# Second expert layer of a four-layer block: one shared group on GpSimd instead of two, row scaling and tile table spread over later shared groups, rank products first on TensorE

## The chip, the cores and the metric

One core of one Trainium2 chip runs the whole program in one launch. The metric is the device time of one execution in microseconds (us). The kernel before takes 1138.09 us, the median of 3 runs (1135.54 to 1146.15).

## The reference

A block of four layers over x of shape (32, 128, 128), that is 4096 rows of 128 numbers, all in f32: cross attention, a top-2 expert layer with 8 experts, cross attention again, and a top-1 expert layer with 16 experts and a shared expert. The change touches the last one:

```python
def _L1_ffn_ref(hidden_states, router_w, gate_up_proj, down_proj, shared_gate_w, shared_up_w, shared_down_w):
    B, S, H = (2, 256, 128)
    N, F, SF, K = (16, 128, 512, 1)
    b, s, h = hidden_states.shape
    hidden = hidden_states.reshape(-1, h)
    t = hidden.shape[0]
    logits = hidden @ router_w.T
    top_vals, top_idx = jax.lax.top_k(logits, K)
    scores = jnp.full_like(logits, -jnp.inf)
    scores = scores.at[jnp.arange(t)[:, None], top_idx].set(top_vals)
    scores = jax.nn.sigmoid(scores.astype(jnp.float32)).astype(hidden.dtype)
    routed_in = hidden[None, :, :] * scores.T[:, :, None]
    gate_up = jnp.einsum('nth,nhf->ntf', routed_in, gate_up_proj)
    gate, up = jnp.split(gate_up, 2, axis=-1)
    routed_out = jnp.einsum('ntf,nfh->nth', up * jax.nn.silu(gate), down_proj)
    expert_sum = routed_out.sum(axis=0)
    shared = jax.nn.silu(hidden @ shared_gate_w.T) * (hidden @ shared_up_w.T) @ shared_down_w.T
    return (shared + expert_sum).reshape(b, s, h)
...
x = x + _L0_xattn_ref(_layernorm(x, axis=-1), ctx_1024, ctx_1024, L0_xattn_Wq, L0_xattn_bq, L0_xattn_Wk, L0_xattn_bk, L0_xattn_Wv, L0_xattn_bv, L0_xattn_Wo, L0_xattn_bo)
x = x + _L0_ffn_ref(_layernorm(x, axis=-1), L0_ffn_gate_w, L0_ffn_gate_up_w, L0_ffn_down_w)
x = x + _L1_xattn_ref(_layernorm(x, axis=-1), ctx_1024, ctx_1024, mask_SxS2_ik0, L1_xattn_Wq, L1_xattn_bq, L1_xattn_Wk, L1_xattn_bk, L1_xattn_Wv, L1_xattn_bv, L1_xattn_Wo, L1_xattn_bo)
x = x + _L1_ffn_ref(_layernorm(x, axis=-1), L1_ffn_router_w, L1_ffn_gate_up_proj, L1_ffn_down_proj, L1_ffn_shared_gate_w, L1_ffn_shared_up_w, L1_ffn_shared_down_w)
```

## The kernel before, in words

There are 32 blocks (NB) of 128 rows. The program is written engine by engine, each engine's instructions in the order in which they stand, with semaphores between them. Names that matter: `x_res` holds the residual, `rows_all` the normalised rows of all blocks (row on the partition), `xT_all` the same rows transposed, `logits1` the router's results, `ps` the eight banks of PSUM, `sc` (as `r_scratch`) and `qT` (as `shared_h`) buffers used again. In the rows of the trace, `l_place` is `L1.place` and `l_weights_at` is `L1.weights_at`.

After the second attention, at about 973 us, the last layer runs in these steps.

1. **Routing.** VectorE (`route`, lines 1096 to 1187) finds the best expert of every row and makes a one-hot mask (copied to `hold_mask`, line 1136). TensorE multiplies it with a triangle and with ones (`ranks`, lines 1563 to 1568: the rank of a row within its block, and the totals). VectorE makes from these the place of every row in a list sorted by expert, each expert's part padded to a multiple of 128 rows (lines 1151 to 1170, `L1.place`). Then, still in `route`, it multiplies all rows of `rows_all` by the sigmoid weight, 8 blocks (SCALE) in each of four instructions (line 1179), and makes the table that tells which expert each of the 48 tiles belongs to (lines 1182 to 1187, `tiles_ready`).
2. **Placing.** GpSimd (`place_rows`, line 448) issues 32 indirect DMAs (line 455) that scatter the blocks of `rows_all` to `xrows1` in DRAM. Its first waits for `place_ready`, and every eighth for the next of the four scalings (`rows_scaled`).
3. **Shared expert.** It works on 8 groups of 4 blocks. Of a group, TensorE makes for each of 4 chunks a gate and an up product (`shared_up`, lines 1774 and 1775), ScalarE the silu of the gate (lines 832 and 836), and another engine the product of both (`shared_h`). After four chunks TensorE multiplies with the down weights (line 1788), and VectorE adds the result to `x_res` (`add_shared`, line 1349). For the first groups (POOLED, 2 of them), GpSimd makes the product of silu and up (line 585), since VectorE is busy with step 1; for that ScalarE also copies the up product to SBUF (line 834). For the others VectorE does (line 1358). TensorE writes the down products of groups 0 and 1 to banks 4 and 5. Groups 0 to 4 (EARLY is 5) run before the experts, groups 5 to 7 after them.
4. **Experts.** SyncE loads the sorted rows (line 336) once all 32 scatters have landed and the table stands. TensorE transposes two tiles, multiplies them with their experts' weights, which GpSimd copies together (lines 467 and 473), and with the down weights: 24 steps of 2 tiles (lines 1579, 1587, 1600). SyncE stores the results to `yrows1` (line 343).
5. **Back to the rows.** When all results are stored, GpSimd issues 32 indirect DMAs that gather them (line 592) to `y1`, VectorE adds them, four blocks at a time (line 1372), and SyncE stores `out` (line 390).

What sets the order around the change is on GpSimd: its products for the pooled groups stand ahead of `place_rows` in one queue.

```python
            for g in range(POOLED):
                for k in range(4):
                    pool.wait_ge(sh["act"], 4 * g + k + 1)
                    ...
                    nc.gpsimd.tensor_tensor(shared_h[:, k, :], shared_copy[:, k % 2, :], shared_gate[:, k % 2, :],
                                            ALU.mult).then_inc(sh["h"], 1)
            place_rows(L1, xrows1, rows_scaled)
```

On TensorE the first two gate and up pairs stand ahead of `ranks(L1)` (lines 1794 to 1796). On VectorE all of `route`, with the four scalings and the table, stands ahead of the first `add_shared`.

## Time and profile before

| what | before |
|---|---|
| median of 3 runs | 1138.09 us (1135.54 to 1146.15) |
| the profiled execution | 1144.93 us, of which the span on the core is 1143.1 us |
| busy: TensorE, VectorE, ScalarE, GpSimd | 1008.9, 620.2, 517.9, 576.8 us |
| shares of the chain that ended last | TensorE 71%, GpSimd 8%, VectorE 7%, issue 5%, ScalarE 4%, DMA 3% |
| mean granted clock of TensorE | 0.932 of full speed |

All times in rows are counted from the start of the span. PE is TensorE, DVE is VectorE, ACT is ScalarE, POOL is GpSimd, SP is SyncE; a q behind a name is its queue. In a row of a timeline the first number is the start, the second the duration (of the whole run of instructions where it ends in x and a count), and the bracket tells how long the engine was idle before it and what it waited for. TensorE's multiplications are recorded with two rows for each f32 product. The granted clock is a share of 2.4 GHz: 1.00, or 0.50 for 1.2 GHz.

### The profile page before, as it was taken

How to read it: one execution, taken by the hardware profiler on the slowest of the kernel's cores; microseconds unless marked ns; L12 is line 12 of the kernel's file. 1: busy time of each engine (PE TensorE's matmuls, PEld its weight loads, DVE VectorE, ACT ScalarE, POOL GpSimd, SP SyncE). 2: the span in 40 equal slices, each digit the busy share in tenths (PEclk: the TensorE clock that was granted, in tenths of full speed). 3: DMA queues.
4: the chain of work that ended last, by engine and by line, in shares of the span. 5: the costliest groups of instructions: out<-in, count | busy, mean ns of one | idle time of the engine just before them, and what ended most of it. 6: DMA issues, size and time to landing. Idle time of an engine off the chain costs nothing.

```text
span 1143.1 us, 25044 instructions
## 1 busy us (share of the span) xinstructions
PE 1008.9 (88%) x7952; PEld 771.9 (68%) x7952; DVE 620.2 (54%) x1395; ACT 517.9 (45%) x1076; POOL 576.8 (50%) x723
## 2 busy tenths in 40 slices
PE   6999999999999995499999973599999997995993
PEld 5677777777777764499999971366666665465862
DVE  4556676667666673122222223589999974831223
ACT  2555555555555551144444421256666664421530
POOL 0222334342525334455555535578888752575656
PEclk9999999999999995699999985599999997997997
DMA  9611222121212222111111111400000000012424
GB/s 339 225 45 45 67 74 62 53 60 46 62 44 62 74 77 67 54 48 48 46 48 46 48 29 28 155 22 28 28 28 28 24 11 10 5 51 69 137 69 117
DMA packets 97744, 73.61 MB, mean 64 GB/s; under 512 B 8288, under 2 KB 92512, under 8 KB 97312
## 3 DMA queue, kind: packets, MB, share of 16 engines
q1 hardware_dynamic: 91552, 60.39, 17.2%
q0 software_dynamic: 6144, 12.60, 3.8%
q8 instruction: 28, 0.46, 0.2%
q14 instruction: 20, 0.16, 0.0%
HBM read 30.49 MB, written 38.27 MB: 60 GB/s over the span
## 4 chain that ended last, share of the span: by engine, by line
PE 71%; POOL 8%; DVE 7%; issue 5%; ACT 4%; DMA 3%; DVEq 1%; SPq 1%; POOLq 0%; ACTq 0%
PE ps L1587 14%; PE ps L1600 7%; PE ps L1672 6%; PE ps L1391 6%; PE ps L1408 5%; PE ps L1419 5%; PE ps L1428 4%; PE ps L1454 4%; PE ps L1678 3%; PE ps L1396 3%; POOL xrows L455 3%; POOL ew L592 3%; PE ps L1660 2%; ACT pT L728 2%; PE ps L1657 2%
## 5 line engine op out<-in xcount | busy, mean ns | idle before, releaser
L409 POOL TENSOR_TENSOR sc<-sc,rinv 128x616 f32<-128x616 f32 x64 | 76.4, 1213 | 223.3 <-DVE rinv L952 223.3
L1197 DVE TENSOR_TENSOR kbd<-ps,qT 128x512 f32<-128x512 f32 (+1 forms) x96 | 60.0, 625 | 214.6 <-PE ps L1587 207.3
L1587 PE MATMUL ps<-qT,rows_all 128*128 128x128 f32 x1344 | 172.5, 281 | 2.3 <-ACT qT L687 1.7
L1587 PEld LDWEIGHTS ps<-qT,rows_all 128*128 128x128 f32 x1344 | 161.7, 196 | 7.8 <-ACT qT L687 6.7
L467 POOL COPY rows_all<-ew 128x1024 f32 (+1 forms) x120 | 92.8, 785 | 113.9 <-PE ps L1587 104.5
L627 ACT COPY pT<-ps 77x512 f32<-77x512 f32 x128 | 71.4, 582 | 116.8 <-PE ps L1419 116.7
L1600 PE MATMUL ps<-rows_all,kbd 128*128 128x128 f32 x672 | 91.3, 276 | 0.1
L728 ACT COPY pT<-ps 77x512 f32<-77x512 f32 x128 | 71.0, 578 | 43.9 <-PE ps L1672 43.1
L1672 PE MATMUL ps<-ident,sc 128*77 128x128 f32 x512 | 81.2, 294 | 10.5 <-POOL sc L519 10.0
L1428 PEld LDWEIGHTS ps<-pT,vv 77*64 77x64 f32 x1024 | 55.2, 139 | 47.5 <-issue 25.5
L519 POOL TENSOR_TENSOR sc<-sc,rinv 128x616 f32<-128x616 f32 x64 | 76.7, 1218 | 16.6 <-DVE rinv L1260 16.4
L1600 PEld LDWEIGHTS ps<-rows_all,kbd 128*128 128x128 f32 x672 | 83.0, 193 | 0.5 <-DVE kbd L1197 0.3
L534 POOL DMA_INDIRECT oT<-yrows,pair_place x64 | 64.7, 1012 | 35.4 <-POOL pair_place L527 25.1
L1419 PE MATMUL ps<-ident,sc 128*77 128x128 f32 x512 | 76.8, 283 | 5.4 <-POOL sc L409 5.4
L1428 PE MATMUL ps<-pT,vv 77*64 77x128 f32 x1024 | 78.9, 287 | 0.0
L693 ACT ACTIVATE qT<-ps 128x512 f32<-128x512 f32 (+1 forms) x96 | 52.2, 544 | 57.1 <-PE ps L1587 57.1
L1672 PEld LDWEIGHTS ps<-ident,sc 128*77 128x77 f32 x512 | 59.0, 154 | 27.1 <-issue 24.5
L1408 PE MATMUL ps<-kbd,xT 128*128 128x462 f32 (+1 forms) x192 | 75.3, 514 | 0.0
L421 POOL DMA_INDIRECT xrows<-rows_all,l_place x64 | 63.4, 991 | 22.8 <-issue 17.1
L1454 PEld LDWEIGHTS ps<-w,oT 128*128 128x128 f32 x512 | 62.4, 196 | 14.7 <-issue 13.8
L1391 PE MATMUL ps<-cpair,qT 128*128 128x154 f32 x512 | 72.1, 300 | 0.0
L1419 PEld LDWEIGHTS ps<-ident,sc 128*77 128x77 f32 x512 | 58.1, 149 | 19.6 <-issue 16.6
(210 smaller groups left out, 1957.1 us busy)
## 6 DMA issues: line engine op xcount, KB each, us to landing
yrows<-zeros SPq DMA_DIRECT2D x16, 1088.0 KB, 5.6
ew<-in_ew SPq DMA_DIRECT2D x1, 6144.0 KB, 18.2
sc<-xrows SPq DMA_DIRECT2D x72, 64.0 KB, 1.8
yrows<-sc SPq DMA_DIRECT2D x72, 64.0 KB, 1.5
rows_all<-xf SPq DMA_DIRECT2D x32, 128.0 KB
xrows<-zeros SPq DMA_DIRECT2D x1, 3072.0 KB, 15.6
ew<-in_ew SPq DMA_DIRECT2D x1, 3072.0 KB, 10.3
sc<-xrows SPq DMA_DIRECT2D x12, 256.0 KB, 2.9
```

The lines of the kernel that those rows point to most:

```text
L409: nc.gpsimd.tensor_tensor(p, p, rinv[:, s, k * HALF_HEADS:(k + 1) * HALF_HEADS].unsqueeze(2) .broadcast_to([P, HALF_HEADS, SK]), ALU.mult) ...
L467: last = nc.gpsimd.tensor_copy(step_in[:, n % 2, k * 2 * L.width:(k + 1) * 2 * L.width], weights[:, bass.ds(at[k], 2 * L.width)])
L519: nc.gpsimd.tensor_tensor(p, p, rinv[:, s, :].rearrange("p (j r) -> p j r", j=4)[:, :, 2 * k:2 * k + 2].unsqueeze(3) .broadcast_to([P, 4, ...
L728: nc.scalar.copy(dst, src).then_inc(done, 1)
L1391: mm = nc.tensor.matmul(ps[:, bank, o:o + 2 * SK], qk_w[:, (h % 2 * C0 + h // 2) * D:(h % 2 * C0 + h // 2 + 1) * D], cpair[:, :], start=Tr ...
L1408: mm = nc.tensor.matmul(ps[:, n, 0:hi - lo], xhT[:, s * P:(s + 1) * P], ckeys[:, s, lo:hi], start=True, stop=True)
L1419: mm = nc.tensor.transpose(ps[0:SK, TB + g % 2, k * P:(k + 1) * P], sc[:, s, h * SK:(h + 1) * SK], ident[:, :])
L1428: mm = nc.tensor.matmul(ps[lo:lo + 64, 5 + g // 2, o:o + P], vv[:, s, h * DK0:(h + 1) * DK0], pT[:, g, k * P:(k + 1) * P], start=True, sto ...
L1454: mm = nc.tensor.matmul(ps[:, 7, 0:D], oT[:, c, :], wo0[:, c * D:(c + 1) * D], start=c == 0, stop=c == C0 - 1)
L1587: mm = nc.tensor.matmul(ps[:, bank, o:o + P], step_in[:, s, at:at + P], xgT[:, s, k * P:(k + 1) * P], start=True, stop=True)
L1600: mm = nc.tensor.matmul(ps[:, 6 + s, k * D:(k + 1) * D], hT[:, s, o:o + P], step_down[:, n, at:at + D], start=c == 0, stop=c == chunks - 1)
L1672: mm = nc.tensor.transpose(ps[0:SK, TB1 + g % 2, k * P:(k + 1) * P], sc[:, s, h * SK:(h + 1) * SK], ident[:, :])
```

## The change

- POOLED goes from 2 to 1: GpSimd makes the products of shared group 0 alone (4 instead of 8), and VectorE those of group 1. Group 1 now also has its down product in bank 4, behind a wait for the `add_shared` of group 0, and ScalarE no longer copies its up products.
- TensorE runs `ranks(L1)` behind the first gate and up pair, not behind the second.
- `route` is cut to what the places need. The sigmoid weight (two short instructions) is made while the rank products are waited for. Of the four scalings the first stands right behind the places; `scale_rows(1)` to `(3)` stand in the middle of shared groups 1 to 3 (ahead of chunk 2), and the tile table in the middle of group 4.
- `place_ready` is raised by the copy that writes the places, and the short copy that stood behind it is gone.
- The last additions (`final`) of groups 0 to 5 stand ahead of the last `add_shared`, in group 7, and no longer behind it.

```diff
-POOLED = 2
+POOLED = 1
@@ VectorE, route
+                nc.vector.tensor_copy(hold_mask[:, 0:n].rearrange("p (b e) -> p b e", e=NE1), mask).then_inc(L1.mask_ready, 1)
+                dve.wait_ge(top_exp, 1)
+                then(nc.vector.tensor_scalar(scale, scale, 1.0, None, ALU.add))
+                then(nc.vector.reciprocal(scale, scale))
                 dve.wait_ge(L1.rank_ready, 2)
...
-                then(nc.vector.tensor_copy(L.place[:, 0:m], at))
-                nc.vector.tensor_copy(ne_small[:, 0, 0:1], at[:, 0:1]).then_inc(L.place_ready, 1)
-                    for n in range(0, NB, SCALE):
-                        rows = rows_all[:, n:n + SCALE, :]
-                        nc.vector.tensor_tensor(rows, rows, scale[:, n:n + SCALE].unsqueeze(2).broadcast_to([P, SCALE, D]),
-                                                ALU.mult).then_inc(rows_scaled, 1)
...
+                nc.vector.tensor_copy(L1.place[:, 0:NB], at).then_inc(L1.place_ready, 1)
+
+            def scale_rows(g):
+                n = g * SCALE
+                rows = rows_all[:, n:n + SCALE, :]
+                nc.vector.tensor_tensor(rows, rows, scale[:, n:n + SCALE].unsqueeze(2).broadcast_to([P, SCALE, D]),
+                                        ALU.mult).then_inc(rows_scaled, 1)
+
+            def tile_table1():
+                nt = L1.tiles
+                end = ne_small[:, 2, 0:NE1]
+                past_end = r_scratch[:, 0:nt * NE1].rearrange("p (j e) -> p j e", e=NE1)
+                expert = r_scratch[:, 1024:1024 + nt]
+                dve.drain()
+                nc.vector.tensor_tensor(past_end, iota[:, 0:nt].unsqueeze(2).broadcast_to([P, nt, NE1]),
+                                        end.unsqueeze(1).broadcast_to([P, nt, NE1]), ALU.is_ge)
+                dve.drain()
+                nc.vector.tensor_reduce(expert, past_end, AX_X, ALU.add)
+                dve.drain()
+                nc.vector.tensor_scalar(L1.weights_at[:, :], expert, float(NE1 - 1), float(3 * L1.width), ALU.min, ALU.mult
+                                        ).then_inc(L1.tiles_ready, 1)
@@ VectorE, shared groups
-            route(L1, logits1[:, :, :], ne_small[:, 3, 0:NE1])
+            route(logits1[:, :, :], ne_small[:, 3, 0:NE1])
+            scale_rows(0)
...
             def shared(g):
                 for k in range(4):
                     s = k % 2
+                    if isinstance(g, int) and g < EARLY and k == 2:
+                        if g < NB // SCALE:
+                            scale_rows(g)
+                        else:
+                            tile_table1()
                     dve.wait_ge(sh["act"], 4 * g + k + 1)
...
+                if isinstance(g, int) and g == NB // GROUP - 1:
+                    for done in range(g - 1):
+                        final(done)
                 add_shared(g)
 
-            for g in range(POOLED):
-                add_shared(g, 4 + g)
-            with dve.Fori(POOLED, EARLY) as g:
+            add_shared(0)
+            for g in range(1, EARLY):
                 shared(g)
             experts(L1)
-            with dve.Fori(EARLY, NB // GROUP) as g:
+            with dve.Fori(EARLY, NB // GROUP - 1) as g:
                 shared(g)
-            for g in range(NB // GROUP):
...
+            shared(NB // GROUP - 1)
+            for g in range(NB // GROUP - 2, NB // GROUP):
+                final(g)
@@ TensorE
             shared_up(0, 0, first=True)
+            ranks(L1)
             shared_up(0, 1, first=True)
-            ranks(L1)
```

How the instructions stand, first on TensorE at the start of the layer. Before: two gate and up pairs (lines 1774 and 1775), then the two rank products, then the third pair.

```order
L1774 MATMUL ps<-w,ew 128x512 [waits c_rl_moved,c_xt_kept,ld_moe1]
L1775 MATMUL ps<-w,ew 128x512
L1774 MATMUL ps<-w,ew 128x512
L1775 MATMUL ps<-w,ew 128x512
L1567 MATMUL ps<-hold_mask,consts 128x512 [waits l1_mask_ready]
L1568 MATMUL ps<-hold_mask,ones 128x512
```

Changed (the line numbers are those of the changed kernel, five lower):

```order
L1769 MATMUL ps<-w,ew 128x512 [waits c_rl_moved,c_xt_kept,ld_moe1]
L1770 MATMUL ps<-w,ew 128x512
L1562 MATMUL ps<-hold_mask,consts 128x512 [waits l1_mask_ready]
L1563 MATMUL ps<-hold_mask,ones 128x512
L1769 MATMUL ps<-w,ew 128x512
L1770 MATMUL ps<-w,ew 128x512
```

The rank products have moved ahead of one pair.

On VectorE, from the places to the first work of the shared groups. Before: places (`l_place`), the sigmoid weight (`rt_small`), four scalings of `rows_all`, the tile table, then the two additions for the groups of GpSimd.

```order
L1169 CAST l_place<-rt_small 128x32 [waits l1_route_step]
L1170 COPY ne_small<-rt_small 128x1 [waits l1_route_step]
L1175 TENSOR_SCALAR rt_small<-rt_small 128x32 [waits top_exp]
L1176 RECIPROCAL rt_small<-rt_small 128x32 [waits l1_route_step]
L1179 TENSOR_TENSOR rows_all<-rows_all,rt_small 128x1024 [waits l1_route_step]
L1179 TENSOR_TENSOR rows_all<-rows_all,rt_small 128x1024 x3
L1183 TENSOR_TENSOR sc<-consts,ne_small 128x768
L1186 TENSOR_REDUCE sc<-sc 128x48 [waits l1_route_step]
L1187 TENSOR_SCALAR l_weights_at<-sc 128x48 [waits l1_route_step]
L1349 TENSOR_TENSOR x_res<-ps,x_res 128x512 [waits sh_down] x2
```

Changed: one scaling (line 1154 there), the addition of group 0 (line 1333), and then group 1 with a scaling between its chunks (line 1354).

```order
L1148 CAST l_place<-rt_small 128x32 [waits l1_route_step]
L1154 TENSOR_TENSOR rows_all<-rows_all,rt_small 128x1024
L1333 TENSOR_TENSOR x_res<-ps,x_res 128x512 [waits sh_down]
L1354 TENSOR_TENSOR qT<-ps,shared_gate 128x512 [waits sh_down,sh_up,sh_act]
L1354 TENSOR_TENSOR qT<-ps,shared_gate 128x512 [waits sh_up,sh_act]
L1154 TENSOR_TENSOR rows_all<-rows_all,rt_small 128x1024
L1354 TENSOR_TENSOR qT<-ps,shared_gate 128x512 [waits sh_up,sh_act] x2
L1333 TENSOR_TENSOR x_res<-ps,x_res 128x512 [waits sh_down]
```

Between the places and the first addition stands one scaling where there were four and the table.

## Rows read from the trace of the kernel before

**Rows 1.** Chain that ended last, from 973 us: start, us, what.

```profile
998.95 1.61 POOL xrows L455
...
1038.76 2.25 DMA xrows<-rows_all,l_place
1041.03 2.66 DMA sc<-xrows
...
1097.11 0.99 POOL ew L592
...
1136.25 3.47 DMA ew<-yrows,l_place
```

**Rows 2.** Timeline of GpSimd, last layer.

```profile
977.63 1.27 POOL L585 TENSOR_TENSOR qT<-shared_copy,shared_gate 128x512 f32<-128x512 f32 x1 [7.80 <-ACT shared_copy L834]
...
982.78 1.27 POOL L585 TENSOR_TENSOR qT<-shared_copy,shared_gate 128x512 f32<-128x512 f32 x1 [2.17 <-ACT shared_copy L834]
984.50 1.26 POOL L585 TENSOR_TENSOR qT<-shared_copy,shared_gate 128x512 f32<-128x512 f32 x1 [0.45 <-ACT shared_copy L834]
...
997.10 1.68 POOL L585 TENSOR_TENSOR qT<-shared_copy,shared_gate 128x512 f32<-128x512 f32 x1 [0.53 <-ACT shared_copy L834]
...
1127.14 1.32 POOL L592 DMA_INDIRECT ew<-yrows,l_place  x1 [0.30 <-issue]
```

**Rows 3.** Timeline of VectorE, last layer.

```profile
976.91 0.43 DVE L1136 COPY hold_mask<-sc 128x512 f32<-128x512 f32 x1
980.40 1.89 DVE L1153 TENSOR_TENSOR_SCAN sc<-ones,ps 128x32 f32<-128x32 f32 x16 [3.06 <-PE ps L1568]
...
983.04 1.03 DVE L1157 TENSOR_SCALAR rt_int<-sc 128x16 int32<-128x16 f32 x1
...
984.54 1.24 DVE L1160 TENSOR_TENSOR ne_small<-ne_small 128x16 f32<-128x16 f32 x1
...
989.14 0.15 DVE L1170 COPY ne_small<-rt_small 128x1 f32<-128x1 f32 x1
...
997.58 2.02 DVE L1183 TENSOR_TENSOR sc<-consts,ne_small 128x768 f32<-128x768 f32 x1
...
1016.69 0.69 DVE L1358 TENSOR_TENSOR qT<-ps,shared_gate 128x512 f32<-128x512 f32 x1 [1.06 <-PE ps L1775]
...
1027.17 0.69 DVE L1358 TENSOR_TENSOR qT<-ps,shared_gate 128x512 f32<-128x512 f32 x1 [1.06 <-PE ps L1775]
...
1126.96 3.78 DVE L1372 TENSOR_TENSOR x_res<-x_res,ew 128x512 f32<-128x512 f32 x6
```

**Rows 4.** Timeline of TensorE, last layer.

```profile
976.74 1.05 PE L1774 MATMUL ps<-w,ew 128*128 128x512 f32 x2
...
978.48 1.02 PE L1567 MATMUL ps<-hold_mask,consts 128*128 128x512 f32 x2
...
1029.63 3.84 PE L1788 MATMUL ps<-ew,qT 128*128 128x128 f32 x32 [0.85 <-DVE qT L1358]
1043.82 0.66 PE L1579 MATMUL ps<-ident,sc 128*128 128x128 f32 x2 [10.35 <-DMA sc<-xrows]
1044.99 2.08 PE L1587 MATMUL ps<-qT,rows_all 128*128 128x128 f32 x8 [0.52 <-ACT qT L687]
...
1053.21 1.16 PE L1587 MATMUL ps<-qT,rows_all 128*128 128x128 f32 x8
...
1055.13 1.15 PE L1587 MATMUL ps<-qT,rows_all 128*128 128x128 f32 x8
```

**Rows 5.** The scalings' line 1179: duration ns min/median/max, first and last start.

```profile
L1179 DVE TENSOR_TENSOR rows_all<-rows_all,rt_small x4: 1225/2286/2289, 989.8 to 995.4; 128x1024 f32<-128x1024 f32 x4
```

**Rows 6.** Stages: length, busy us (count) of PE, PEld, DVE, ACT, POOL, granted clock, DMA share, GB/s.

```profile
955.00:961.00 6.00, 4.92 (x50) 3.41 (x46) 1.86 (x8) 3.16 (x9) 3.00 (x3) 0.89 0.02 4
1038.00:1052.00 14.00, 7.21 (x31) 6.43 (x32) 0.85 (x2) 2.26 (x6) 6.26 (x18) 0.51 0.22 66
```

**Rows 7.** The gathers' line 592: from issue to landing.

```profile
DMA to landing us min/median/max: 2.4/2.5/4.5
```

100 lines of the change are left out of this document (33 added, 67 removed).

## The prediction

> **What bounds the kernel now.** I read first the chain of work that ended last, cut to the last layer, since the change touches nothing before it. From 998.95 us on the chain doesn't run through arithmetic but through GpSimd's queue: 32 scatters, the first at 998.95, the last issued at 1038.76 and landed at 1041.0; then SyncE's load of the sorted rows; then the experts; then 32 gathers, from 1097.11 to 1136.25, and the last one's landing [rows 1]. So the last layer is two rows of 32 issues at one pace, with the experts between them, and what starts a row of issues earlier moves the end.
>
> Next I asked on the timeline of GpSimd what the first scatter waited for. GpSimd's eighth product of the pooled groups starts at 997.10 and takes 1.68 [rows 2], so it ends at 998.78, and the scatter follows 0.17 later. On the timeline of VectorE the places stood at 989.29 (989.14 + 0.15) [rows 3], and the first scaling of eight blocks takes 1.2 to 2.3 us [rows 5]: from about 991.5 the scatter would have been free to go. The last product for the pooled groups ends it, not the routing. And the timeline of TensorE shows the experts' first transpose at 1043.82, after 10.35 us of idle time behind the last down product of the early shared groups (1029.63 + 3.84 = 1033.47), waiting for the load [rows 4]. TensorE therefore has 10.35 us of room, and the scatters' row alone holds the experts up.
>
> **The start of the scatters: -9.2 us.** I follow three engines to it.
>
> TensorE: today a gate and up pair starts at 976.74 and the rank products at 978.48 [rows 4]. Ranks now come first, but need the mask, which VectorE has ready at 976.91 + 0.43 = 977.34 [rows 3]. So they start at 977.4, 1.1 earlier, and VectorE's scan, which follows their start by 980.40 - 978.48 = 1.92 [rows 3, 4], starts at 979.3. TensorE idles some 0.5 us ahead of them, in a stretch in which it has just come to full clock. The two rank products take 1.74 (978.48 - 976.74 is what a pair takes), so the second pair slips from 976.74 to about 979.1.
>
> GpSimd: its first product, at 977.63, is fed by the first pair and stays. The second would follow its pair by 2.6 as today and start at about 981.7; the third, a pair later (1.7), at 983.4; the fourth waits for chunk two's buffers and ends at about 986.8. Now that is the last. GpSimd is then free, 12 us earlier than today.
>
> VectorE: from the scan to the places it takes 989.29 - 980.40 = 8.89 today. Two short operations in it are stretched: 1.03 at 983.04 and 1.24 at 984.54, and both end when a product of GpSimd ends (982.78 + 1.27, 984.50 + 1.26) [rows 2, 3]. In the new order three operations meet a product (about 0.8, 1.1 and 0.4 us of waiting against 0.9 and 1.1 today): +0.4. The copy behind the places goes: -0.2. The places stand at 979.3 + 9.1 = 988.4. The weight's two short operations fit the wait for the ranks (3.06 idle today [rows 3]). Then one scaling. Its shortest is 1.23, its median 2.29, and GpSimd multiplied all that time [rows 5, 2]; now GpSimd waits, so I take 1.2. The first scatter goes at 988.4 + 1.2 + 0.17 = 989.8 instead of 998.95: -9.2. With the median of 2.29 it would be -8.1.
>
> **The scatters' own pace: +0.3 us.** The row takes 1038.76 - 998.95 = 39.81 today [rows 1]. It now runs beside three scalings and the table, all VectorE operations with both inputs in SBUF. Do they slow an issue down? The nearest row: six additions of that kind fill 1126.96 to 1130.74, and of the three gathers issued in there one took 1.32 where the first of all took 0.99 [rows 3, 2, 1]. So 0.3 for 3.8 us of such work. Four operations of together about 4.6 us: +0.3; from below 0, from above their full length, +4.6.
> The Trainium skill (SBUF — State Buffer, section "Who interferes with whom") says that a VectorE operation with two SBUF inputs keeps a GpSimd operation out that reads SBUF, while descriptors are starved by the two-port modes; the stretched operations above are what it describes. Taken at its strictest, it gives the +4.6, which is the second rival below; the additions beside the gathers speak for its milder reading.
>
> Are the scalings in time? Scatter 8 is due 8 x 1.26 = 10.1 after the first, at 1000; scaling 1 stands in group 1 at about 993. The shared groups repeat every 1027.17 - 1016.69 = 10.48 [rows 3], scatters every 10.1 per eight, so the other two have 6 us of room as well. The table, at about 1025, is due when all has landed, at 1032.
>
> **Does TensorE become the bound? 0 us.** GpSimd's last product ends at 986.8; the down product of group 0 starts there. Four more groups of at most 10.48: the last down product starts by 1028.8, ends by 1032.7, and its addition by 1033.4. The scalings stand ahead of chunk 2, where VectorE has 1.06 idle today [rows 3]. A scaling of 1.2 delays that product by 0.2, and TensorE, which is a pair ahead, doesn't feel it; the table (2.0 for its long operation while GpSimd worked, and two short ones [rows 3]) costs group 4 about 1 us on VectorE and little behind it. The experts are ready at 989.8 + 39.8 + 0.3 + 5.06 = 1035.0, where 5.06 is today's way from the last issue to the first transpose (1043.82 - 1038.76) [rows 1, 4]. The scatters still decide, by about 2 us.
>
> **The clock at the joint: -0.7 us.** Today TensorE's granted clock is 0.51 over 1038 to 1052 [rows 6], so half speed, behind the idle time. Three steps there take 1053.21 - 1044.99 = 8.22; at full clock a step is 1.92 (1055.13 - 1053.21) [rows 4], three are 5.8. The cold start costs 2.4. After the change TensorE idles about 2.3 us and not 10.35. But over 955 to 961 its mean is 0.89, so it fell in there although TensorE was busy for 4.92 of the 6 us [rows 6]: short gaps can do it too, and the experts' first steps have gaps. I expect it to fall for a shorter time: 0.7 of the 2.4 comes back. Bounds 0 and -2.4.
>
> **The tail: -0.7 us.** GpSimd's gathers keep their pace. The last landed 3.47 after its issue, the median is 2.5 [rows 1, 7]; today's stores of the output start only after the additions from 1126.96 and run beside it. Now five of six additions stand ahead of that, at about 1122 in today's count, and their stores are over sooner. I take 0.7 of the 1.0. The last `add_shared` waits behind the sixth addition for a gather that lands some 3 us later, but TensorE has nothing behind it and the last two gathers come later still. Bounds +0.4 (a second meeting as at 1127.14) and -1.0.
>
> **The sum.** -9.2 + 0.3 - 0.7 - 0.7 = -10.3. The profiled execution takes 1144.93, which becomes 1134.6. The median of the runs is 1138.09, 6.8 lower, and no row puts that difference into the last layer; taken off there, it gives 1127.8. That is 0.9% faster. About 1% (11.4 us) is what a measurement of this kernel can tell from no change, and the runs of before alone spread over 10.6 us.
>
> **Rivals.**
> First, the joint stays warm. TensorE's gap is short enough for the clock to stay up, all 2.4 come back instead of 0.7, and the tail gives its whole 1.0: 1125.8. For it: the gap shrinks from 10.35 to 2.3. Against it: the fall before 961, without any long gap.
> Second, GpSimd is shut out. Each scaling and the table hold an issue up for their full length: +4.6 for +0.3, and the first scaling takes 2.3: -9.2 + 1.1 + 4.6 - 0.7 - 0.4 = -4.6, so 1133.5. For it: short VectorE operations did wait for whole products of GpSimd [rows 2, 3]. Against it: three gathers beside the additions, only one of them longer.
> Third, TensorE's clock goes the other way, slower than before. With ranks first there is a gap at 977, just when the clock has risen. If it falls back and stays at half speed in the shared groups, a group takes up to 10 us more. The margin to the scatters is 2 us and the gain 9, so it decides from about one group at half clock, and with two groups the experts start at about 1053: 9 us later than today, 1147. For it: the fall between 955 and 961 [rows 6]. Against it: the first pair, which raises it, stays as it is, and then TensorE idles half a microsecond.
> Fourth, the change gives less than it says, since the places come later. VectorE's chain meets GpSimd's products in other spots than I laid out; if every short operation met a whole one (three by 1.3), places stand at about 990.5 and the sum is -8: 1130. This is within the forecast's own range.
>
> **How the numbers follow.** Forecast with the fourth (1125.5 to 1131) 0.62; first rival 0.18; second 0.14; third 0.06. The terms' own bounds reach from -12.6 (0 for the pace, -2.4, -1.0) to -3.1 (first scaling slow, +4.6, 0, +0.4), so 1125.5 to 1135.0; the upper end needs all of them bad at once, and the lower one has the spread of the runs below it, which I put at 3 us. I give 1122.5 to 1134.0. Faster by over 1% means below 1126.7: most of the first rival (0.15) and a third of the forecast (0.22), together 0.37; slower only the third, 0.06 with the whole of it; within 1% the rest, 0.57.
>
> **What would show it right or wrong.** In the changed profile: rank products at 977.4 and the scan at 979.3; four products of GpSimd, the last ending at 986.8; the first scatter at 989.8 and the last issue near 1029.9; scalings of about 1.2 in groups 1 to 3; first transpose of the experts at 1035, with some 2 us of idle time before it, waiting for the load and not for the last shared group; last gather issued at about 1126. A scatter of over 1.3 beside a scaling speaks for the second rival; a granted clock of 1.00 over the joint for the first; below 1.00 between 978 and 1030 for the third. I would be wrong if the chain ran through TensorE between 990 and 1035, or if GpSimd waited for `rows_scaled` in the middle of its row.

## The result, and the profile after

| | before | after |
|---|---|---|
| median of 20 runs each | 1144.14 us (1135.54 to 1146.32) | 1134.54 us (1127.78 to 1138.1) |
| profiled execution, its span | 1144.93, 1143.1 us | 1134.08, 1132.3 us |
| mean granted clock of TensorE | 0.932 | 0.934 |

The ratio after to before is 0.9918, with a 95% interval of 0.9900 to 0.9935: 0.8% faster. The forecast of 1127.8 was 6.7 us too low, and 1134.54 lies 0.54 above its range.

The instructions ahead of the last layer are the same in both kernels, and yet that layer starts at another time in every trace. So I count from T, the start of `route`'s first VectorE instruction: 973.08 before, 970.36 after. From T to the end of the span it is 170.02 before and 161.94 after. The change is worth 8.08 us there, and the other 2.72 of the 10.8 between the two spans lie ahead of it. (In microseconds the interval of the ratio is 7.4 to 11.4, so the runs alone can't tell 8.1 from 10.3; the rows can.)

The chain that ended last, after (start, us, what), answers to [rows 1]:

```profile
988.34 1.09 POOL xrows L455
...
1028.56 2.25 DMA xrows<-rows_all,l_place
1030.83 2.66 DMA sc<-xrows
...
1086.89 1.00 POOL ew L592
...
1125.66 2.46 DMA ew<-yrows,l_place
```

It still runs through the two rows of 32 issues. The first scatter is at T + 17.98 and was at T + 25.87: 7.89 earlier. The rows take 1028.56 - 988.34 = 40.22 (39.81 before) and 1125.66 - 1086.89 = 38.77 (39.14 before); the last landing takes 2.46 and took 3.47.

GpSimd's timeline after, for [rows 2]:

```profile
974.93 1.26 POOL L585 TENSOR_TENSOR qT<-shared_copy,shared_gate 128x512 f32<-128x512 f32 x1 [7.82 <-ACT shared_copy L834]
979.58 1.27 POOL L585 TENSOR_TENSOR qT<-shared_copy,shared_gate 128x512 f32<-128x512 f32 x1 [3.38 <-ACT shared_copy L834]
981.29 1.26 POOL L585 TENSOR_TENSOR qT<-shared_copy,shared_gate 128x512 f32<-128x512 f32 x1 [0.45 <-ACT shared_copy L834]
983.58 1.27 POOL L585 TENSOR_TENSOR qT<-shared_copy,shared_gate 128x512 f32<-128x512 f32 x1 [1.03 <-ACT shared_copy L834]
988.34 1.09 POOL L455 DMA_INDIRECT xrows<-rows_all,l_place  x1 [3.49 <-DVE rows_all L1154]
...
1002.38 1.29 POOL L455 DMA_INDIRECT xrows<-rows_all,l_place  x1 [0.30 <-issue]
```

There are four products, the last ends at 984.85, and then GpSimd idles for 3.49 us and waits for the first scaling. The releaser of the first scatter is now VectorE. VectorE's timeline after, for [rows 3]:

```profile
974.19 0.43 DVE L1125 COPY hold_mask<-sc 128x512 f32<-128x512 f32 x1
...
977.26 1.89 DVE L1134 TENSOR_TENSOR_SCAN sc<-ones,ps 128x32 f32<-128x32 f32 x16 [2.17 <-PE ps L1563]
...
979.91 0.97 DVE L1138 TENSOR_SCALAR rt_int<-sc 128x16 int32<-128x16 f32 x1
...
981.34 1.24 DVE L1141 TENSOR_TENSOR ne_small<-ne_small 128x16 f32<-128x16 f32 x1
...
984.28 1.12 DVE L1146 TENSOR_TENSOR sc<-sc 128x512 f32<-128x512 f32 x1
...
986.16 0.18 DVE L1148 CAST l_place<-rt_small 128x32 int32<-128x32 f32 x1
986.25 1.22 DVE L1154 TENSOR_TENSOR rows_all<-rows_all,rt_small 128x1024 f32<-128x1024 f32 x1
...
1001.62 1.22 DVE L1154 TENSOR_TENSOR rows_all<-rows_all,rt_small 128x1024 f32<-128x1024 f32 x1
...
1022.68 0.96 DVE L1164 TENSOR_TENSOR sc<-consts,ne_small 128x768 f32<-128x768 f32 x1
```

Three operations are stretched by a product, as laid out ahead (0.97, 1.24, 1.12), and the way from scan to places is 986.34 - 977.26 = 9.08. The scaling takes 1.22 with GpSimd waiting; in [rows 5] three of four took about 2.3 beside its products. It ends at 987.47, and the scatter comes at 988.34, 0.87 later.

TensorE's timeline after, for [rows 4]:

```profile
974.67 1.63 PE L1562 MATMUL ps<-hold_mask,consts 128*128 128x512 f32 x2 [0.44 <-DVE hold_mask L1125]
976.14 1.02 PE L1563 MATMUL ps<-hold_mask,ones 128*128 128x512 f32 x2
...
1026.24 3.84 PE L1783 MATMUL ps<-ew,qT 128*128 128x128 f32 x32 [1.03 <-DVE qT L1354]
1033.62 0.57 PE L1574 MATMUL ps<-ident,sc 128*128 128x128 f32 x2 [3.54 <-DMA sc<-xrows]
1034.70 2.08 PE L1582 MATMUL ps<-qT,rows_all 128*128 128x128 f32 x8 [0.52 <-ACT qT L687]
...
1042.47 1.16 PE L1582 MATMUL ps<-qT,rows_all 128*128 128x128 f32 x8
```

The idle time ahead of the experts has shrunk from 10.35 to 3.54, and the load still ends it. The first three steps take 1042.47 - 1034.70 = 7.77 (8.22 before). Stages after, for [rows 6], with the same columns:

```profile
970.00:975.00 5.00, 4.19 (x6) 1.50 (x6) 4.40 (x9) 2.88 (x5) 0.07 (x1) 0.50 0.00 0
975.00:980.00 5.00, 5.00 (x11) 2.09 (x11) 2.76 (x19) 1.41 (x3) 1.61 (x2) 0.93 0.01 2
...
1034.00:1041.00 7.00, 6.02 (x28) 5.43 (x28) 0.85 (x2) 1.98 (x6) 3.32 (x12) 0.53 0.13 40
1041.00:1048.00 7.00, 6.88 (x56) 6.18 (x54) 1.70 (x4) 4.40 (x12) 3.90 (x14) 1.00 0.31 84
```

The rank product at 974.67 starts at half clock (0.50, so 1.2 GHz) and takes 1.63 where the next one takes 1.02; the clock rises to 1.00 at T + 5.3, and before it rose at T + 3.7. The experts' first steps run at half clock too. And the gathers' landing, for [rows 7]:

```profile
DMA to landing us min/median/max: 2.4/2.5/3.9
```

The whole difference between the two traces, from T:

| term | forecast | measured |
|---|---|---|
| first scatter | -9.2 | -7.89 |
| row of scatters | +0.3 | +0.41 |
| last issue to the experts' first transpose | 0 | 0 (5.06 twice) |
| experts: first steps | -0.7 | -0.45 |
| experts: later steps, and the step into them | 0 | +0.43 |
| row of gathers | 0 | -0.37 |
| last gather to last addition | -0.7 with the row below | -1.00 |
| last addition to the end of the span | | +0.79 |
| sum | -10.3 | -8.08 |

### The profile page after: what moved, and what is told of

Its sections match the earlier page's. It is cut to its first block, busy times and chain, and to the rows that moved or that the text cites. A ratio compares the mean times of both kernels' runs of the same rounds, so it can differ in the third digit from the quotient of the medians.

```text
span 1132.3 us, 25029 instructions
## 1 busy us (share of the span) xinstructions
PE 1005.4 (89%) x7952; PEld 768.7 (68%) x7952; DVE 618.6 (55%) x1398; ACT 515.4 (46%) x1072; POOL 568.7 (50%) x719
## 4 chain that ended last, share of the span: by engine, by line
PE 66%; DVE 10%; POOL 8%; issue 6%; ACT 4%; DMA 3%; POOLq 1%; DVEq 1%; SPq 1%; ACTq 0%
PE ps L1582 13%; PE ps L1595 6%; PE ps L1386 6%; PE ps L1667 5%; PE ps L1403 5%; PE ps L1414 5%; PE ps L1423 4%; PE ps L1449 4%; PE ps L1391 3%; PE ps L1673 3%; POOL xrows L455 3%; POOL ew L592 3%; PE ps L1655 2%; ACT pT L728 2%; PE ps L1652 1%
## 5 line engine op out<-in xcount | busy, mean ns | idle before, releaser
L693 ACT ACTIVATE qT<-ps 128x512 f32<-128x512 f32 (+1 forms) x96 | 52.2, 544 | 58.4 <-PE ps L1582 58.3
L1449 PEld LDWEIGHTS ps<-w,oT 128*128 128x128 f32 x512 | 62.4, 196 | 14.6 <-issue 13.8
L1386 PE MATMUL ps<-cpair,qT 128*128 128x154 f32 x512 | 69.7, 294 | 0.0
## 6 DMA issues: line engine op xcount, KB each, us to landing
ew<-in_ew SPq DMA_DIRECT2D x1, 3072.0 KB, 10.3
```

Of the source, the lines that this page charges most:

```text
L1386: mm = nc.tensor.matmul(ps[:, bank, o:o + 2 * SK], qk_w[:, (h % 2 * C0 + h // 2) * D:(h % 2 * C0 + h // 2 + 1) * D], cpair[:, :], start=Tr ...
L1449: mm = nc.tensor.matmul(ps[:, 7, 0:D], oT[:, c, :], wo0[:, c * D:(c + 1) * D], start=c == 0, stop=c == C0 - 1)
```

## Experiments

Each kernel is the changed one with a single edit, unless it says otherwise. The text on record beside each says what it was to tell. Results of all twelve stand in one table, counted from T, with the ratio to runs of the kernel before that were made beside them; "idle" is TensorE's idle time ahead of the experts' first transpose, "experts" the time from their first product to the first product of shared group 5.

| kernel | scan | first scatter | row | first transpose | idle | experts | T to end | median, ratio to before (95%) |
|---|---|---|---|---|---|---|---|---|
| before | 7.32 | 25.87 | 39.81 | 70.74 | 10.35 | 48.52 | 170.02 | 1144.14 |
| after | 6.90 | 17.98 | 40.22 | 63.26 | 3.54 | 48.60 | 161.94 | 1134.54, 0.9918 (0.9900 to 0.9935) |
| after_again | 6.72 | 17.78 | 40.22 | 62.99 | 3.47 | 48.68 | 161.88 | 1135.11, 0.9906 (0.9872 to 0.9939) |
| u1_all_upfront | 6.40 | 17.47 | 40.28 | 65.80 | 0.79 | 46.24 | 162.03 | 1136.52, 0.9934 (0.9899 to 0.9969) |
| u2_two_groups | 6.39 | 25.73 | 40.65 | 71.39 | 11.06 | 48.80 | 170.36 | 1144.7, 1.0019 (0.9984 to 1.0053) |
| u3_ranks_second | 8.38 | 19.02 | 41.27 | 65.32 | 6.04 | 47.96 | 163.52 | 1138.17, 0.9965 (0.9940 to 0.9990) |
| u4_additions_last | 6.40 | 17.46 | 40.23 | 62.68 | 3.47 | 48.16 | 161.25 | 1136.13, 0.9939 (0.9909 to 0.9969) |
| f1_fill_joint | 7.09 | 18.16 | 40.23 | 64.06 | 0.69 | 46.33 | 160.37 | 1134.6, 0.9924 (0.9895 to 0.9953) |
| f2_fill_start | 6.40 | 17.47 | 40.24 | 62.73 | 3.51 | 48.02 | 160.98 | 1132.45, 0.9918 (0.9879 to 0.9957) |
| f3_small_first | 6.40 | 16.67 | 41.02 | 62.82 | 3.61 | 48.12 | 161.25 | 1134.98, 0.9917 (0.9882 to 0.9952) |
| f4_all_three | 8.79 | 19.30 | 41.02 | 65.42 | 0 | 46.43 | 161.83 | 1134.22, 0.9918 (0.9886 to 0.9949) |
| g1_warm_second | 7.37 | 18.01 | 41.28 | 64.16 | 2.42 | 48.91 | 163.08 | 1134.87, 0.9917 (0.9878 to 0.9956) |
| g2_warm_first | 7.37 | 18.43 | 40.22 | 63.73 | 0 | 46.49 | 160.18 | 1131.78, 0.9886 (0.9854 to 0.9919) |
| h1_double_scaling | 6.75 | 17.83 | 41.26 | 64.06 | 2.62 | 46.32 | 160.42 | one run, 1133.34 |

The medians can't tell most of these kernels apart: the intervals of their ratios are 6 to 9 us wide. The rows can: a stage counted from T repeats within some tenths where its instructions are unchanged and TensorE's clock is the same. The scan shows it. Where the clock rises by T + 4.1 and ranks stand behind the first pair, it comes at 6.39 to 6.40; with a rise at T + 5.0 at 6.72 and 6.75, at T + 5.3 at 6.90, at T + 5.7 at 7.09.

### Which part of the change carries the gain

All scalings and the table at once, behind the places:

```diff
-            scale_rows(0)
+            for k in range(NB // SCALE):
+                scale_rows(k)
+            tile_table1()
@@ shared(g): no scale_rows(g) or tile_table1() ahead of chunk 2
```

> The changed kernel with the spreading undone: all four scalings and the tile table stand again behind the places, ahead of the shared groups. T is the start of the routing's first VectorE instruction; in the changed kernel the first scatter starts at T+18.0 and the experts' first transpose at T+63.3. Theory (GpSimd's queue decided, the spreading only protects TensorE): first scatter unmoved at T+18.0; VectorE comes to the first addition some 4.4 us later, the five shared groups end as much later, and TensorE's idle time of 3.5 us ahead of the experts is used up, so the first transpose comes 1 to 2 us later: total 0 to 2 us over the changed kernel. Rival (the spreading gave the gain): first scatter back by 5 us or more, total 5 us or more over the changed kernel.

The scatters start no later than after the change (17.47 against 17.98, and the half microsecond is the clock's rise) and their row is as long. What spreading saves is further on: VectorE's additions and products come later, and the shared groups end 5.3 us later. TensorE around the joint, its timeline in this kernel:

```profile
1034.64 3.84 PE L1780 MATMUL ps<-ew,qT 128*128 128x128 f32 x32 [0.85 <-DVE qT L1351]
1039.27 0.44 PE L1571 MATMUL ps<-ident,sc 128*128 128x128 f32 x2 [0.79 <-DVE x_res L1335]
1040.22 1.16 PE L1579 MATMUL ps<-qT,rows_all 128*128 128x128 f32 x8 [0.52 <-ACT qT L687]
...
1045.74 1.16 PE L1579 MATMUL ps<-qT,rows_all 128*128 128x128 f32 x8
```

The first transpose waits for VectorE's addition and no longer for the load; it comes 2.5 us later. But TensorE stops only for 0.79 us, its clock stays at 1.00 over the joint, the first product takes 1.16 instead of 2.08, and the experts take 46.24 instead of 48.60. The two cancel: 162.03 against 161.94. Spreading gains 2.5 us of early start and pays 2.4 of cold clock.

Two pooled groups again, the rest of the change kept:

```diff
-POOLED = 1
+POOLED = 2
-            add_shared(0)
-            for g in range(1, EARLY):
+            add_shared(0, 4)
+            scale_rows(1)
+            add_shared(1, 5)
+            for g in range(2, EARLY):
```

> The changed kernel with two pooled groups again, everything else kept: GpSimd makes 8 products ahead of the scatters. Theory: the first scatter follows the eighth product; without three scalings beside them the products are shorter than before (1.3 instead of up to 2.3), so it starts at T+23 to T+24 and not at T+18.0, and the total is 5 to 6 us over the changed kernel, 3 to 4 under the kernel before. Rival (scalings ahead of the scatters were the wait): first scatter at T+18, total within 1 us of the changed kernel.

Nothing of the gain is left: 170.36, a little more than before. GpSimd's timeline in this kernel:

```profile
985.84 1.27 POOL L585 TENSOR_TENSOR qT<-shared_copy,shared_gate 128x512 f32<-128x512 f32 x1 [1.02 <-ACT shared_copy L834]
991.15 1.27 POOL L585 TENSOR_TENSOR qT<-shared_copy,shared_gate 128x512 f32<-128x512 f32 x1 [4.04 <-PE ps L1785]
...
997.43 1.26 POOL L585 TENSOR_TENSOR qT<-shared_copy,shared_gate 128x512 f32<-128x512 f32 x1 [1.00 <-ACT shared_copy L834]
998.87 1.09 POOL L455 DMA_INDIRECT xrows<-rows_all,l_place  x1 [0.18 <-issue]
```

The products are short (1.27, where two of the last ones before took 1.68), but before each GpSimd waits 0.5 to 4 us for ScalarE or TensorE. The second group is paced by that chain and not by its own 1.27, so faster products don't end it earlier. The gain hangs on GpSimd's queue: the scatters must not stand behind the second group, and while they do, the rest of the change gives nothing. (The text on record expected 5 to 6 us over the changed kernel; it is 8.4.)

Ranks behind the second pair, as before:

```diff
             shared_up(0, 0, first=True)
-            ranks(L1)
             shared_up(0, 1, first=True)
+            ranks(L1)
```

> The changed kernel with the rank products behind the second pair again. The prediction's step says: 1.1 us later for the scan, first scatter at T+18.9, total 0.9 us over the changed kernel. Rival: the gap that ranks first make, and a clock that is still at half speed, eat most of it: the scan starts at most 0.5 us later than the changed kernel's T+6.9, and the first scatter is within 0.3 us of T+18.0.

Scan at 8.38 instead of 6.90, the end 1.58 later than after the change. The clock stayed low until T + 5.7 here, as in f1_fill_joint below, which has ranks first: against that kernel the scan is 1.29 later and the first scatter 0.86. So the order alone is worth about 0.9 us at the first scatter, near the 1.1 of the prediction. The row is 1.05 longer than after the change, since two issues start 0.42 and 0.37 behind the start of a scaling and take 1.64 and 1.67 instead of 0.96; that is where the scalings happen to fall, and the section on scalings below tells how it works.

The additions at the end again:

```diff
-                if isinstance(g, int) and g == NB // GROUP - 1:
-                    for done in range(g - 1):
-                        final(done)
...
-            for g in range(NB // GROUP - 2, NB // GROUP):
+            for g in range(NB // GROUP):
                 final(g)
```

> The changed kernel with all eight last additions behind the last shared addition again. Prediction's step: the stores of the output run beside the last gathers again, one gather is stretched by 0.3 to 0.4, the last one lands 3.5 us after its issue and not 2.5, total 1.0 to 1.4 us over the changed kernel. Rival: from the last landing to the end of the span is then shorter (3.4 us, not 4.1), so the gain is given back and the total is within 0.5 us.

The last addition comes 3.18 after the last gather's issue (2.49 after the change), but the span then ends 3.43 later and not 4.15. So 0.7 is gained at the landing and given back at the end: this edit is worth nothing that I can tell. In both traces the last store is issued right behind the last addition; SyncE's wait for that store takes 1.9 in both and ends 2.3 behind the addition. The difference comes after it, when the engines meet at the end of the program: there SyncE waits 0.9 for the others after the change, and 0.2 in this kernel and before. What keeps them is open.

### Where the rest of the forecast went

Multiplications into banks that nobody reads then fill TensorE's gap ahead of the experts; no result is used. That holds for all the fillings below.

```diff
+            def fill(n, bank):
+                for k in range(n):
+                    nc.tensor.matmul(ps[:, bank, 0:2 * P], ident[:, :], consts[:, :], start=True, stop=True)
...
             shared(EARLY - 1, last=True)
+            fill(8, 7)
```

> The changed kernel with eight extra TensorE products (128x256, constants, into a bank that nobody reads) behind the last early shared group, 3.4 us of work in the 3.5 us of idle time ahead of the experts. Theory (the cold start costs 2.4 us, as the kernel with all scalings ahead showed without such idle time): the granted clock stays at 1.00 over the joint, the first three expert steps take 5.5 to 5.9 us and not 7.8, first product to shared group 5 takes 46.3 and not 48.6, and from T (start of the routing) to the end it is 159.6 and not 161.9. Rival (the clock falls anyway in the gaps of the first steps): steps of 2.97 as before, nothing gained.

The clock stays at 1.00 over the joint, and the experts take 46.33 instead of 48.60: 2.3 back, which is what [rows 4] had given as the price of the cold start (2.4). The end is 1.6 earlier and not 2.3: the first scatter was 0.2 later, and the way from the last issue to the first transpose was 5.67 against 5.06, because the last scatter landed 2.88 behind its issue and not 2.25. One trace doesn't tell whether the filling has to do with that.

Three such multiplications ahead of the last transposes of the attention part, to have the clock up when the layer starts:

```diff
+            for k in range(3):
+                nc.tensor.matmul(ps[:, 0, 0:2 * P], ident[:, :], consts[:, :], start=True, stop=True)
             turn_rows1(PAIRS + 3)
```

> The changed kernel with three such extra products ahead of the last transposes of the attention layer, where TensorE idles 2.4 us at half clock. Theory (the half clock, not the order, decides how early the ranks come): the clock is at 1.00 when the rank products start, the scan starts at T+6.2 to T+6.4 and not T+6.9, the first scatter at T+17.3 to T+17.5. Rival (the clock rises by itself late enough to miss them whatever TensorE does in that gap): scan at T+6.9.

Too little to raise it at will: the clock was at 0.50 from T - 13.8 to T + 3.3, against T - 11.7 to T + 5.3 after the change. Scan at 6.40, but u1_all_upfront, u4_additions_last and f3_small_first have that without a filling. So the 0.5 us is a matter of when the clock happens to rise, not of this edit.

A smaller first scaling, of the two blocks that the first two scatters read:

```diff
-                    if scaled is not None and n % SCALE == 0:
-                        pool.wait_ge(scaled, n // SCALE + 1)
+                    if n == 0:
+                        pool.wait_ge(scaled, 1)
+                    if n == 2 or n % SCALE == 0 and n:
+                        pool.wait_ge(scaled, n // SCALE + 2)
...
-            scale_rows(0)
+            scale_rows(0, 0, 2)
+            scale_rows(0, 2, SCALE)
```

> The changed kernel with the first scaling cut in two, blocks 0 and 1 first, and the scatters waiting for that part alone. Theory (VectorE's chain, not GpSimd, now ends the wait for the first scatter, plus 0.85 us in which GpSimd wakes up): the two blocks take 0.35 and not 1.22, so the first scatter starts 0.8 to 0.9 earlier behind the places, at T+17.1, and everything behind it as much, T to the end 161.1. Rival (issuing is bound elsewhere, the start moves and the row grows by as much): row of scatters 41 and not 40.2.

The first scatter is 0.8 earlier (16.67 against 17.47 in kernels with the same scan), and the row 0.8 longer: nothing gained. GpSimd's timeline in this kernel:

```profile
989.72 1.09 POOL L457 DMA_INDIRECT xrows<-rows_all,l_place  x1 [2.69 <-DVE rows_all L1156]
...
993.66 1.75 POOL L457 DMA_INDIRECT xrows<-rows_all,l_place  x1 [0.30 <-issue]
```

and VectorE's:

```profile
988.43 1.29 DVE L1156 TENSOR_TENSOR rows_all<-rows_all,rt_small 128x256 f32<-128x256 f32 x2
...
993.36 1.21 DVE L1156 TENSOR_TENSOR rows_all<-rows_all,rt_small 128x1024 f32<-128x1024 f32 x1
```

The issue at 993.66 falls 0.30 behind the start of a scaling (993.36 to 994.57) and takes 1.75 instead of 0.96. In the changed kernel the scaling runs from 991.18 to 992.39; the issue at 991.01 had started before it and took its usual 0.96, and the next, at 992.28, started 0.11 ahead of its end and lost nothing.

All three together:

> All three together. If they add: clock at 1.00 over the joint, first scatter at T+16.3 to T+16.6, T to the end 158 to 158.8, 3 to 4 us under the changed kernel and 11 to 12 under the kernel before (ratio about 0.989). If TensorE becomes the bound at the joint, because the scatters are done earlier and the extra products stand in its queue, at least 1 us of that is missing, and the first transpose waits for the last shared addition or follows the extra products directly.

The joint gives its 2.2 (46.43), but the start loses more than f3_small_first gains: scan at 8.79. TensorE's timeline at the start of the layer in this kernel:

```profile
973.61 1.02 PE L1779 MATMUL ps<-w,ew 128*128 128x512 f32 x2
977.82 1.72 PE L1565 MATMUL ps<-hold_mask,consts 128*128 128x512 f32 x2 [3.19 <-DVE hold_mask L1127]
979.34 1.91 PE L1566 MATMUL ps<-hold_mask,ones 128*128 128x512 f32 x2
```

and VectorE's:

```profile
976.39 1.37 DVE L1127 COPY hold_mask<-sc 128x512 f32<-128x512 f32 x1
```

Here the clock came up ahead of the layer, the first pair took half as long, TensorE idled 3.19 us for the mask, and the clock fell back to 0.50 from T + 5.6 to T + 9.1. The rank products took 1.72 and 1.91 for 1.0 each. The scan is 1.89 later than after the change, from two causes of equal size. The mask was ready 0.94 later, since its copy took 1.37 and not 0.43, and from the start of the rank products to the scan it took 3.54 and not 2.59. The second is the third rival's mechanism, in small: 1 us (1.6 against full clock), not 18. The first is what the next two kernels show alone.

So the clock has to be held up on both sides of the wait for the mask. Fillings in all gaps of the attention part's tail, at the wait for the mask, and at the joint, with ranks second and first:

```diff
@@ g1_warm_second: fillings of one to five in the gaps from the last head's attention on
             shared_up(0, 0, first=True)
-            ranks(L1)
             shared_up(0, 1, first=True)
+            fill(1, 6)
+            ranks(L1)
...
+            fill(8, 7)
@@ g2_warm_first: the same fillings, but
             shared_up(0, 0, first=True)
+            fill(5, 6)
             ranks(L1)
             shared_up(0, 1, first=True)
...
+            fill(8, 7)
```

> The changed kernel with extra TensorE products (constants, into a bank nobody reads) in the gaps of the attention layer's last block, and eight at the joint, and with ranks behind the second pair again. Theory (the half clock from T-13 to T+4 comes from these gaps; at full clock two pairs fit into the wait for the mask, so ranks lose nothing by standing second): clock 1.00 from T-13 to T+60, scan at T+6.2 to T+6.4, first scatter at T+17.0 to T+17.5, the joint warm, T to the end 159 to 160, and the last block of attention 2 to 3 us shorter (from the last smax to T: 19 instead of 21.5). Rival (the extra products stand in the way, or the clock falls whatever TensorE does): T to the end 161 or more, or a later T.

> The same with ranks behind the first pair, as in the changed kernel, and five extra products between that pair and the ranks, so that TensorE isn't idle while it waits for the mask. Theory (in the kernel with all three edits the clock rose early and then fell in a gap of 3.2 us ahead of the ranks): with the gap filled the rank products run at full clock, scan at T+6.2 to T+6.4, T to the end as in the kernel with ranks second, within 0.5 us, since GpSimd's second product comes later but the places don't. Rival (the order matters even at full clock): the two differ by 1 us or more.

In both the clock is 1.00 from the start of the layer to the joint, and still the scan comes at 7.37, later than after the change. What went wrong is on VectorE. GpSimd's first product in g2_warm_first:

```profile
977.06 1.30 POOL L585 TENSOR_TENSOR qT<-shared_copy,shared_gate 128x512 f32<-128x512 f32 x1 [6.22 <-ACT shared_copy L834]
```

and VectorE's copy of the mask in the same trace:

```profile
977.26 1.38 DVE L1125 COPY hold_mask<-sc 128x512 f32<-128x512 f32 x1
```

The copy takes 0.43 in the changed kernel and 1.38 here (1.38 in g1_warm_second too, and 1.37 in f4_all_three), since at full clock GpSimd's product starts 0.9 us earlier (T + 3.64, not + 4.57), 0.20 ahead of the copy, and holds it up until 978.36 (977.06 + 1.30). The ranks wait for the mask. What the clock gives at the start, this collision takes. (The Trainium skill, SBUF — State Buffer, section "Who interferes with whom", says that a VectorE copy may enter a two-port mode, and that whoever issues first then keeps the shared ports for its whole instruction and the other is blocked; these two rows agree.)

The joint is what g2_warm_first gains: experts 46.49, T to end 160.18, the lowest of all, and 1131.78 us, 1.1% below before. Against the changed kernel that is 1.7 us in the rows; the two ratios overlap, so the runs don't prove it. In g1_warm_second the same filling did not hold the clock: the shared groups ended earlier (T + 58.3, against T + 60.2) and the row was 1.06 longer, so 2.42 us of idle time were left behind the filling. The clock fell at T + 64.5 (2.4 GHz to 1.2), and 2.4 us were lost there.

### What a scaling costs the scatters

The scalings 1 to 3 each get a second operation of the same size and kind ahead of it, whose result is not used:

```diff
+                            n = g * SCALE
+                            nc.vector.tensor_tensor(r_scratch[:, 1100:1100 + SCALE * D].rearrange("p (b d) -> p b d", d=D),
+                                                    rows_all[:, n:n + SCALE, :], rows_all[:, n:n + SCALE, :], ALU.mult)
                             scale_rows(g)
```

> The changed kernel with a second VectorE operation of the scalings' shape (both inputs in SBUF, its result unused) ahead of each of scalings 1 to 3: 3.7 us more of such work beside the scatters. My reading (an issue waits at most for the operation in progress when it starts, and only once): the row of scatters takes 40.2 to 41.5 us. Second rival (an operation shuts issues out for its length): 43 us or more. The shared groups end up to 1.5 us later, the experts' first transpose stays 5.06 us behind the last scatter.

The row takes 41.26, 1.04 more. Two issues are held up for 0.95 each. GpSimd's timeline:

```profile
1003.08 1.91 POOL L455 DMA_INDIRECT xrows<-rows_all,l_place  x1 [0.31 <-issue]
1005.29 0.96 POOL L455 DMA_INDIRECT xrows<-rows_all,l_place  x1 [0.30 <-issue]
```

and VectorE's:

```profile
1002.94 1.22 DVE L1348 TENSOR_TENSOR sc<-rows_all 128x1024 f32<-128x1024 f32 x1
1004.07 1.22 DVE L1154 TENSOR_TENSOR rows_all<-rows_all,rt_small 128x1024 f32<-128x1024 f32 x1
```

The issue starts 0.14 behind the first operation and is held until that one ends (1002.94 + 1.22 = 1004.16; the issue has lost 0.95 of the 1.08 left). The second operation follows without a gap and costs nothing more. So an issue waits once, for the operation that runs when it starts, and loses what is left of it less about 0.13. In the changed kernel that gives 0.33 at 1002.38 (scaling until 1002.84), 0.33 at 1012.82 and 0.27 at 1023.25 (table), 0.93 in all; the row is only 0.41 longer because the first issue is 0.52 shorter than before (1.09 against 1.61). Those 0.52 are the same stall: in the trace of before the table's operation ran until 999.60 (997.58 + 2.02), 0.65 behind the start of the first issue at 998.95. The second rival (full length, +4.6) is refuted, and so is a price by length of operation: it goes by how much is left of it when the issue starts.

### The same kernel again

> The changed kernel itself once more, beside the three above on the same chip. Both theories: ratio to the kernel before 0.990 to 0.9935, first scatter at T+17.5 to T+18.0, T to the end 161 to 162; T itself anywhere between 965 and 974, as in the kernels so far, which share every instruction ahead of it.

161.88 from T, against 161.94: the layer repeats within 0.1 as a whole, and within 0.3 at every stage of the table. T itself was 964.12 against 970.36, 6.2 us apart with the same program, and over all kernels it lies between 964.12 and 973.47. T goes with TensorE's clock far ahead of the layer, where the instructions are the same: from 670 to 760 us its mean is 0.72 in the run with T at 964.12, 0.66 in the one with 970.36, and 0.64 before, with 973.08. What makes the clock differ from run to run no kernel here tests.

## Why the prediction was wrong

**The step that failed is the last one, from the sum to the median.** The sum was -10.3, and on the profiled execution it gave 1134.6; that execution's counterpart took 1134.08, which is in part luck, as the next paragraph shows. The text then took off the 6.8 us by which the median of three runs lay below the profiled execution and forecast 1127.8. Twenty runs of before have a median of 1144.14, and 18 of them lie between 1141.55 and 1146.32: the profiled execution had been typical, and two of the three runs behind the median (1135.54 and 1138.09) were the odd ones. From 1144.14 the same sum gives 1133.8, inside the range and 0.7 below the median measured. The text saw the 10.6 us of spread, and should have taken the profiled execution as the second witness that it was.

**The sum was also 2.2 us too large in the layer, and an upstream difference hid it.** -10.3 was forecast, -8.08 is what the rows from T show, and 2.72 came from an earlier T that the change did not make. The largest mis-sized term is the start of the scatters, 1.3 us. By terms:

- Start of the scatters, -9.2, measured -7.89. The ranks started where forecast (T + 4.31), and the chain of 9.1 (9.08), the scaling of 1.2 (1.22) and the three stretched operations were right. Two sizes were off. The ranks' way to the scan was taken at full clock as 1.92 and took 2.59, since the first rank product started at T + 4.31 and the clock rose at T + 5.3, and not at T + 3.7 as in the trace of before: 0.7, of which 0.5 is bad luck with the rise (the scan comes at 6.40 in kernels in which it is early enough). And the 0.17 from release to first scatter was read from a GpSimd that came straight from a product; a first indirect DMA behind a wait needs 0.87: 0.7. A product of GpSimd behind a wait does not: the one at 979.58 starts 0.08 behind the end of ScalarE's copy (979.50). The trace of before had the long way, in the chain ahead of the first gather of [rows 1]:

```profile
1094.10 2.18 DMA yrows<-sc
...
1096.32 0.79 issue
```

  The last store landed at 1096.28 and the first gather started at 1097.11, 0.83 later.
- The scatters' pace, +0.3, measured +0.41. The size was right by luck, by two errors that cancel: three stalls of together 0.93, and a first issue that is 0.52 shorter, since before it met the table.
- TensorE as the bound, 0: right. The last down product ended at T + 59.72 (forecast 59.6), 3.54 ahead of the load instead of 2.3 because the scatters came later.
- The clock at the joint, -0.7, measured -0.45 in the first steps and given back in later ones, so 0. The mechanism of the first rival is real: f1_fill_joint and g2_warm_first get 2.3 and 2.1 back. But 3.54 us of idle time was enough for the clock to fall; it fell in all five kernels with 3.47 to 3.61.
- The tail, -0.7. The landing gave 1.00, the end took 0.79 back; with the gathers' row (-0.37) it comes to -0.58. u4_additions_last shows that the moved additions are not the cause of a gain: 0.7 of the landing is theirs, and so is what the end of the program takes back.

**The rivals.** The fourth (places later, -8) has the number that the layer shows, but by luck: its cause, each short operation of VectorE waiting for a whole product, did not happen, and the clock and the first issue behind a wait gave it. The second is refuted as written, since a scaling costs its rest and not its length. Its sign, a scatter of over 1.3 beside a scaling, was just missed after the change (1.29) and is there in u3_ranks_second (1.67) and f3_small_first (1.75), so the sign did not tell the two prices apart. The third is refuted as written too, and its mechanism appeared in f4_all_three at a price of 1 us. One reading beside the second rival was loose: of the two stretched operations, only the one at 984.54 has two inputs in SBUF, the one at 983.04 has one.

What stays open: what holds the engines up for 0.7 us at the end of the program when the additions are moved, and why the experts' later steps lost half a microsecond (their whole stretch is 48.60, and 47.96 to 48.16 in four kernels with the same cold start); no kernel was made for either.

## What to carry to other kernels

If a profiled execution and a median of few runs disagree, let the sum stand on both and reach over both with the range; and count a change from an instruction just ahead of it, since stretches that it doesn't touch moved by up to 9 us here. Moving work out of a queue gains only up to the next thing that the queue waits for, and from then on the way out of that wait is part of the path. A gap that a faster stage opens on TensorE may be paid with a cold clock behind it: ending a stage sooner is worth something only if what follows starts sooner too, or if the gap is filled.

## What the runs showed of the hardware

- GpSimd starts its first indirect DMA behind a wait 0.83 to 0.87 us behind the end of what released it (a landing, a scaling), and 0.17 to 0.18 behind a product of its own. A product behind a wait started 0.08 behind its release.
- An indirect DMA's issue waits for a VectorE operation with two inputs in SBUF that runs when it starts (0.27 to 0.95 us measured), once, even if the next follows directly. One that starts behind the issue does not hold it up. The Trainium skill (SBUF — State Buffer, section "Who interferes with whom") infers that such an operation does not hold up the writing of descriptors, since that needs the write side alone; the issue of an indirect DMA is held up in these rows all the same, and the measurement decides. Their issue has a list of places in SBUF among its inputs (`l_place`), and no run here tells whether reading it or writing descriptors is what waits.
- A 128x512 copy in SBUF on VectorE went from 0.43 to 1.38 us beside one product of GpSimd that started 0.20 earlier, in each of three kernels.
- TensorE's clock is not told by the length of a gap alone: behind 2.42 us idle it fell to 1.2 GHz (g1_warm_second), behind 2.62 it stayed at 2.4 (h1_double_scaling), behind 3.47 to 3.61 it fell each of five times. A cold start of the experts costs 1.5 to 2.7 us: they take 46.24 to 46.49 in the five kernels with the clock up, and 47.96 to 48.91 in the nine without.
